# V first in block one, four V staging tiles, and the last two FFN blocks side by side in an attention-and-FFN kernel on eight cores

## The diff under test

It has five parts.

1. Block one computes V first, then Q, K, and V of block two; the weights are loaded in the order wv, wq, wk. The stores of V and its gather are issued between and right after the weight loads. The gather of later blocks is issued three slots later than before.
2. V has four staging tiles, not two; the space is that of two of the four `attT` buffers.
3. VectorE normalises the softmax right after the row maxima, and takes the residual and the statistics of the Wfc tiles later; half of the copies from PSUM to `attT` go to ScalarE. The attention has 148 slots.
4. The last two FFN blocks (6 and 7) are worked cycle by cycle side by side. The B products of block 7 run on GpSimd, with eight further tiles for the sums of block 7.
5. The last coupling of block 6 comes as columns straight from TensorE, as those of block 7 did, and the coefficients take fewer GpSimd instructions.

The diff, cut to its core:

```diff
+AV_ACT = (0, 1)
+R0 = [3] * 4 + [2] * 10 + [0] * 2
+NSLOT = 148
...
         elif r == 0:
-            for ch in (2 * p, 2 * p + 1):
-                add_dense("QKVV"[ch // 8], ch // 24, ch % 8, t)
+            for ch in range(sum(R0[:p]), sum(R0[:p + 1])):
+                add_dense("VQKV"[ch // 8], ch // 24, ch % 8, t)
...
+NC = [(n, c) for n in range(NB - 2) for c in range(3)] + [(n, c) for c in range(3) for n in (NB - 2, NB - 1)]
...
-    attT = at("attT", 4096, BF16, 164096)
+    attT = at("attT", 2048, BF16, 164096)
-    Vs = [at("Vs%d" % i, 1024, BF16, 205056 + 2048 * i) for i in range(2)]
+    Vs = [at("Vs%d" % i, 1024, BF16, o) for i, o in enumerate((205056, 207104, 168192, 170240))]
...
     scalar_program, evict:
-                if v >= 10:
-                    a.wait_ge(dVs[v % 2], 16 * (v // 2 - 2))
-                dst = Vp[v] if v < 8 else Vs[v % 2]
+                if v >= 8:
+                    a.wait_ge(dVs[v % 4], 16 * (b - 1))
+                dst = Vp[v] if v < 8 else Vs[v % 4]
...
     scalar_program, slots:
-            for i in d:
+            for i in d[:1]:
                 evict(i)
+            if 0 <= ut < NU and (t - LAG_FC) % 4 in AV_ACT:
+                evict_av(ut)
+            for i in d[1:]:
+                evict(i)
...
     vector_program, slots:
                 negmax(u)
+            if 0 <= u - 1 < NU:
+                normalise(u - 1)
+            for i in late[1:]:
+                residual(i)
+            if late:
+                statistics(DENSE[late[0]][1])
             for i in fc[:1]:
                 residual(i)
-            if 0 <= u - 1 < NU:
-                normalise(u - 1)
-            if 0 <= ut < NU:
-                evict_av(ut)
-            for i in fc[1:]:
-                residual(i)
-            if fc:
-                statistics(DENSE[fc[0]][1])
+            late = fc
...
+            if 0 <= ut < NU and (t - LAG_FC) % 4 not in AV_ACT:
+                evict_av(ut)
...
     vector_program, the last two blocks:
+        coupling(q)
+        cycle_two(NB - 2)
+        second_product(NB - 2, range(8))
+        final_v(j - 1)
+        coupling(q + 1)
+        cycle_two(NB - 1)
+        final_v(j)
+        final_v(j + 1)
+        coupling(q + 2)
+        cycle_three(NB - 2)
+        coupling(q + 3)
+        cycle_three(NB - 1)
         coupling_columns(0, 2)
...
     gpsimd_program:
+        def second_product_last():
+            n = NB - 1
+            g1 = G[n % 2][:, 0:512]
+            y, z = yY[n % 2], zZ[n % 2]
+            g.wait_ge(sM, 8 * SQ[n, 1] + 8)
+            for k in range(9):
+                if k < 8:
+                    g.wait_ge(sB, 8 * n + k - 1)
+                    g.tensor_tensor(tmv[k % 2][:, :], y[:, k * 512:(k + 1) * 512], g1, ALU.mult).then_inc(sMB, 1)
+                if k >= 1:
+                    g.wait_ge(sMB, 8 * n + k)
+                    g.tensor_tensor(z[:, (k - 1) * 512:k * 512], z[:, (k - 1) * 512:k * 512],
+                                    tmv[(k - 1) % 2][:, :], ALU.subtract).then_inc(sB, 1)
+
+        for n in range(NB - 2):
             coefficients(n)
+        second_product_last()
+        coefficients(NB - 2)
+        coefficients(NB - 1)
...
     sync_program:
-                src = bass.AP((dwq, dwk, dwv)[(i - 2) // 4], (i - 2) % 4 * 256, [[8192, 128], [1024, 8], [1, 256]])
+                src = bass.AP((dwv, dwq, dwk)[(i - 2) // 4], (i - 2) % 4 * 256, [[8192, 128], [1024, 8], [1, 256]])
             s.dma_start(F0[i % 4][:, :], src).then_inc(dF[i % 4], 16)
+            if i >= 10:
+                store_v(i - 10)
+        gather_v(0)
...
-            if 2 <= b < NB and p == 0:
+            if 1 <= b < NB and p == 3:
                 gather_v(b)
```

More of the change, by code:

```diff
@@ L28 @@
 LAG_FC = 19
-XSLOT = {LAG_FC + 4 * j + (4 if j < NT - 2 else 2): j for j in range(NT)}
-NSLOT = 147
+XSLOT = {LAG_FC + 4 * j + (4 if j < NT - 2 else 3): j for j in range(NT)}
+AV_ACT = (0, 1)
+R0 = [3] * 4 + [2] * 10 + [0] * 2
+NSLOT = 148
 QKV_ORD = {0: 0, 1: 1, 2: 2, 4: 3, 5: 4, 6: 5, 8: 6, 9: 7, 10: 8, 12: 9, 13: 10, 14: 11}
@@ L83 @@
     _last[_b] = _i
+NC = [(n, c) for n in range(NB - 2) for c in range(3)] + [(n, c) for c in range(3) for n in (NB - 2, NB - 1)]
+POS = {nc_: i for i, nc_ in enumerate(NC)}
+SQ = {nc_: i for i, nc_ in enumerate([nc_ for nc_ in NC if nc_[1] > 0])}
 def build_nc():
@@ L170, in build_nc @@
         (18944, 20992, 23040, 25088, 27136, 61440, 63488, 205056))]
+    A1z = [at("A1z%d" % i, 512, F32, 65536 + 2048 * i) for i in range(8)]
     G = [at("G%d" % i, 1536, F32, 49152 + 6144 * i) for i in range(2)]
@@ L385, in layer4, with columns @@
             mm.then_inc(sL4, 1)
-        def columns(c):
-            if c == 0:
+        def columns(n, c):
+            if (n, c) == (NB - 1, 1):
                 te.wait_ge(sEV, EVN[IDX[("Z", NB - 1, 7)]])
-            te.wait_ge(sH3, 2 * (3 * NB - 3 + c) + 2)
+            te.wait_ge(sH3, 2 * POS[n, c] + 2)
+            out = DB[2] if c == 0 else DB[0]
+            o = 32 if n == NB - 2 else c * 8
             for i in range(4):
                 for k in range(2):
-                    mm = te.matmul(DB[0][:, c * 8 + i * 2: c * 8 + i * 2 + 2],
+                    mm = te.matmul(out[:, o + i * 2: o + i * 2 + 2],
                                    h3[:, k * 512 + i * 128: k * 512 + i * 128 + 128],
@@ L436, in tensor_program @@
                 dense(i)
[L437 removed]
+            if t == NSLOT - 4:
                 dense(N_ATT_DENSE)
                 layer2(0, range(8))
[L441 removed]
+        for n in range(NB - 2):
             q = 3 * n
[L443 removed]
+            f = [IDX[("YZ"[i // 8], n + 1, i % 8)] for i in range(16)]
             if n > 0:
@@ L491, in tensor_program @@
             layer3(q + 2)
[L492 to L496, removed]
+            layer2(q + 3, range(8))
+            layer4(q + 2)
             for i in f[9:11]:
                 dense(i)
+        y = [IDX["Y", NB - 1, i] for i in range(8)]
+        z = [IDX["Z", NB - 1, i] for i in range(8)]
+        q = POS[NB - 2, 0]
+        dense(y[0])
+        layer3(q)
+        dense(y[1])
+        layer4(q)
+        for i in y[2:]:
+            dense(i)
+        layer2(q + 1, range(8))
+        dense(z[0])
+        layer3(q + 1)
+        layer2(q + 2, range(0, 4))
+        layer4(q + 1)
+        columns(NB - 1, 0)
+        layer2(q + 2, range(4, 8))
+        dense(z[1])
+        dense(z[2])
+        layer3(q + 2)
+        dense(z[3])
+        layer4(q + 2)
+        for i in z[4:]:
+            dense(i)
+        layer2(q + 3, range(8))
+        layer3(q + 3)
+        layer4(q + 3)
+        columns(NB - 1, 1)
+        layer2(q + 4, range(8))
+        layer3(q + 4)
+        columns(NB - 2, 2)
+        layer2(q + 5, range(8))
+        layer3(q + 5)
+        columns(NB - 1, 2)
     def scalar_program(a):
@@ L546, in evict_pt, with evict_av @@
             a.activation(PT[u % 2][:, :], TBh[:, 0:512], AF.Copy).then_inc(sPT, 1)
+        def evict_av(u):
+            j = u // 4
+            a.wait_ge(sAV, u + 1)
+            if u % 4 == 0 and j >= 2:
+                a.wait_ge(sDN, IDX[("FC", j - 2, 1)] + 1)
+            a.activation(bass.AP(attT, (j % 2) * 1024 + (u % 4) * 32, [[2048, 64], [8, 4], [128, 8], [1, 8]]),
+                         bass.AP(AVB, 0, [[512, 64], [128, 4], [8, 8], [1, 8]]), AF.Copy).then_inc(sAVe, 1)
+            a.activation(bass.AP(attT, 64 * 2048 + (j % 2) * 1024 + (u % 4) * 32,
+                                 [[2048, 64], [8, 4], [128, 8], [1, 8]]),
+                         bass.AP(AVB, 64, [[512, 64], [128, 4], [8, 8], [1, 8]]), AF.Copy).then_inc(sAVo, 1)
         def evict_x1(j):
@@ L652, in scalar_program @@
                 evict_x1(XSLOT[t])
-        for n in range(NB):
+        for n in range(NB - 2):
             q = 3 * n
-            f = [IDX[("YZ"[i // 8], n + 1, i % 8)] for i in range(16)] if n + 1 < NB else []
+            f = [IDX[("YZ"[i // 8], n + 1, i % 8)] for i in range(16)]
             prev = [4 * (n - 1) + i for i in range(3)] if n > 0 else []
-            more = n + 1 < NB
             if n > 0:
@@ L707, in scalar_program @@
             tanh(q + 1)
[L708 to L714, removed]
+            for k in range(3):
+                gelu_first(n + 1, k)
             for i in f[3:4]:
                 evict(i)
-            if more:
-                gelu_first(n + 1, 3)
+            gelu_first(n + 1, 3)
             gelu_next(q + 2, 0)
@@ L726, in scalar_program @@
             gelu_next(q + 2, 3)
-            if more:
-                gelu_first(n + 1, 4)
+            gelu_first(n + 1, 4)
             gelu_next(q + 2, 4)
@@ L732, in scalar_program @@
             gelu_next(q + 2, 5)
-            if more:
-                gelu_first(n + 1, 5)
+            gelu_first(n + 1, 5)
             gelu_next(q + 2, 6)
-            if more:
-                gelu_first(n + 1, 6)
+            gelu_first(n + 1, 6)
             gelu_next(q + 2, 7)
@@ L740, in scalar_program @@
                 evict(i)
```

(131 more changed lines are left out.)

183 lines of the change are left out of this document (97 added, 86 removed).

## The program it belongs to

```python
Q = (x @ Wq.T).reshape(b, s, 16, 64)          # K and V alike
scores = jnp.einsum('bshd,bstd->bsht', Q, K) / 8
out = jnp.einsum('bsht,bstd->bshd', softmax(scores), V).reshape(b, s, 1024)
x = layernorm(x + out @ Wfc.T)
out = x
for _ in range(3):
    tf = sigmoid(gelu(gelu(gelu(out @ w1) @ w2) @ w3) @ w4)
    coupling = 0.1 + adaptive_range * (0.7 * gf + 0.3 * tf - 0.5) * 2.0
    out = out + coupling * twist(out)         # o_r,o_i,p_r,p_i -> p_r,-p_i,-o_r,o_i
x = layernorm(x + out)
```

## The kernel as it stood

| | before |
|---|---|
| time, median of 3 runs | 1202.13 us (1197.24 to 1212.41) |
| the profiled execution, its time | 1201.87 us |
| its span on the slowest core | 1200.3 us (cores: 1181.6 to 1200.3) |
| TensorE matmul busy | 1043.0 us (87%) |
| VectorE, ScalarE, GpSimd busy | 746.9, 733.0, 164.1 us |
| mean granted TensorE clock | 0.954 |
| chain of work that ended last | TensorE 48%, VectorE 17%, issue 15%, DMA 13%, ScalarE 4% |

### One profiled run, no edit

How to read it: one execution, slowest core, us unless ns; L and a number is a source line. 1 busy time by engine, 2 the same in 40 slices (tenths; PEclk the granted TensorE clock), 3 DMA queues, 4 the chain that set the end, 5 groups by cost and what they waited for, 6 DMA issues and landing times.

```text
span 1200.3 us, 22081 instructions; the slowest of 8 cores (1181.6 to 1200.3 us)
## 1 busy us (share of the span) xinstructions
PE 1043.0 (87%) x5936; PEld 512.7 (43%) x5936; DVE 746.9 (62%) x1359; ACT 733.0 (61%) x1938; POOL 164.1 (14%) x385
## 2 busy tenths in 40 slices
PE   2774998999999999899999769999999999999852
PEld 0332554555555555455554434444444444444320
DVE  1311676776777777667778664746666575747495
ACT  0222665656656666466666554758676767776755
POOL 0000000000000000000001001041505040405063
PEclk9977999999999999899999879999999999999976
DMA  9998876676876764756737422030515151422225
GB/s 216 266 159 117 147 159 112 162 158 135 177 142 151 172 132 98 148 134 151 163 102 171 120 74 62 1 89 5 152 43 153 38 140 59 118 72 71 71 106 193
DMA packets 212900, 148.24 MB, mean 123 GB/s; under 512 B 132759, under 2 KB 190359, under 8 KB 211102
## 3 DMA queue, kind: packets, MB, share of 16 engines
q1 hardware_dynamic: 210414, 132.25, 45.6%
q0 software_dynamic: 2368, 14.58, 6.7%
HBM read 94.23 MB, written 50.37 MB: 120 GB/s over the span
## 4 chain that ended last, share of the span: by engine, by line
PE 48%; DVE 17%; issue 15%; DMA 13%; ACT 4%; DVEq 1%; SPq 1%; POOL 0%; ACTq 0%; POOLq 0%
PE D L338 31%; DMA v_scr<-Vs 5%; PE S L360 5%; DVE tmp L843 3%; PE AV L360 2%; PE T L360 2%; DVE Z L860 2%; PE T L268 2%; PE AV L283 2%; DMA v_scr<-Vp 2%; DVE st L807 2%; DVE s L801 2%; DMA F<-wk 1%; DVE Pn L777 1%; DMA F<-xT 1%
## 5 line engine op out<-in xcount | busy, mean ns | idle before, releaser
L508 ACT ACTIVATE Pe<-S,nm 128x128 bf16<-128x128 f32 x512 | 182.4, 377 | 117.5 <-DVE nm L767 116.6
L338 PE MATMUL D<-xT,w 128*128 128x512 bf16 x768 | 186.9, 383 | 0.6
L338 PE MATMUL D<-xT,wq 128*128 128x512 bf16 x512 | 123.5, 387 | 23.8 <-DVE wq L898 23.8
L360 PE MATMUL S<-h,w 128*128 128x512 bf16 x384 | 116.7, 386 | 23.8 <-ACT h L572 23.6
L338 PE MATMUL D<-wv,xT 128*128 128x512 bf16 x512 | 124.4, 390 | 10.7 <-DVE wv L898 10.7
L338 PE MATMUL D<-wfc,attT 128*128 128x512 bf16 x512 | 130.3, 401 | 1.1 <-DVE attT L788 1.1
L767 DVE TENSOR_REDUCE nm<-S 128x4 f32<-128x512 f32 x128 | 88.2, 689 | 62.1 <-PE S L255 61.3
L338 PE MATMUL D<-xT,wk 128*128 128x512 bf16 x512 | 119.8, 378 | 3.5 <-DVE wk L898 3.5
L546 ACT ACTIVATE PT<-T 128x512 bf16<-128x512 bf16 x128 | 78.1, 610 | 60.6 <-PE T L268 60.3
L338 PEld LDWEIGHTS D<-xT,w 128*128 128x128 bf16 x768 | 74.7, 98 | 92.0 <-issue 6.4
L508 ACT ACTIVATION_READ_ACCUMULATOR Pe<-S,nm 128x1 f32 x512 | 109.9, 215 | 0.0
(11 more groups left out here) (138 smaller groups left out, 1739.3 us busy)
## 6 DMA issues: line engine op xcount, KB each, us to landing
xr<-xr SPq DMA_DIRECT2D x32, 512.0 KB, 6.0
s_scr<-s SPq DMA_DIRECT2D x32, 512.0 KB, 3.9
sL<-s_scr SPq DMA_DIRECT2D x28, 512.0 KB, 4.9
out<-oT SPq DMA_DIRECT2D x28, 384.0 KB, 4.3
QX<-Qs SPq DMA_DIRECT2D x32, 256.0 KB, 4.1
V<-v_scr SPq DMA_DIRECT2D x128, 64.0 KB
x_scr<-x1T SPq DMA_DIRECT2D x32, 256.0 KB, 5.5
xT<-x_scr SPq DMA_DIRECT2D x32, 256.0 KB, 4.4
```

What stands on the lines that cost most here:

```text
L338: mm = te.matmul(out, l, r, start=(k == 0), stop=(k == 7))
L360: mm = te.matmul(L2B[m][:, :], w2[:, k * 512 + m * 128: k * 512 + m * 128 + 128], h1[q % 2][:, k * 512:(k + 1) * 512], start=(k == 0), sto ...
L508: ins = a.activation(Pe[u % 2][:, g * 128:(g + 1) * 128], S[u % 2][:, g * 128:(g + 1) * 128], AF.Exp, bias=nm[:, j:j + 1], scale=1.0, accu ...
```

## Timing with the edit

Faster: a run takes 4.0% less time than it did.

The changed kernel takes 1156.32 us (median of 4 runs, 1155.52 to 1157.74), the kernel before beside it 1203.7 us: a ratio of 0.9603, 95% interval 0.954 to 0.9666. The profiled execution took 1155.87 us, with a span of 1154.0 us on the slowest core; TensorE's matmuls are busy 1010.7 us (88%), VectorE 703.1, ScalarE 781.3, GpSimd 171.7 us.

A forecast was written before the change was run, and what follows sets the result against it. The prediction took TensorE to bound the attention and the FFN; gains of 15 (head) + 20 (attention) + 12 (tail) = 47 us off 1202 gave 1155 us, 8 times in 10 between 1130 and 1180.

The forecast's parts named there:

- The attention's term: Attention, 300 to 600 us: 15.5 us idle plus 6 clock loss, about 5.4 a block; 20 us gained over seven blocks.
- The staging part of that term: Attention: ScalarE waits for one of two V tiles each block, TensorE then for PT, 19.4 us; four tiles end it.
- The head's term: Head: V first removes the hole of about 21 us around TensorE's wait for V's gather; 15 us counted as gain.
- The prediction's caution: Head: V's traffic in front delays wk, K's shuffle and wfc, so not all of about 21 us goes; 15 counted.
- The tail's term: Tail: blocks 6 and 7 side by side, B products on GpSimd: up to 15.4 + 4 us; 12 us counted as gain.

## Afterwards

### Why the prediction was right in its sum and wrong in its terms

The prediction was 1155 us and the kernel takes 1156.3 us, but two of its three terms had the wrong sign and the third was too small by a factor of 3.5. By the stages of the two traces the head lost 14.3 us, the attention gained 69.9 and the FFN with the end lost 10.8. That makes 44.8 us by the stages of the profiled executions (47.4 by the medians of all runs), and the forecast 47 us came out by luck, because the errors cancelled.

**The main cause is VectorE's order in the attention's slots, with the half of the copies to attT given to ScalarE.** Put back together they lengthen the attention (first to last Wfc matmul) by 42.1 us of the 69.9, from 514.8 to 556.9; the order alone 34.3, the copies alone 4.7. Before, the next slot's row maxima stood on VectorE behind a residual and statistics of the Wfc tile. ScalarE, which needs them for the softmax's exps, waited for them 84.6 us from 160 to 600 us, 90.0 with order and copies put back, and 3.2 in the changed kernel. TensorE then waited for the normalised softmax: 25.8 us in all before, 22.6 with both put back, 3.6 now. With the order alone put back it waited for the transposed softmax instead, which ScalarE evicts behind the exps (18.1 us from 160 to 600 us). Four slots shrink from 18.05 to 16.96 us. The order's edit also moves the copies to attT, the first layernorm's output and its token sums, and what each of these moves is worth was not separated.

**The attention's term, "I count 20 us for seven blocks, leaving out the rest as waits for the softmax", is the step that failed there.** What was left out was the larger part. It was read from TensorE's idle time and clock alone, 15.5 + 6 us from 300 to 600 us; after the change TensorE is busy 298.15 us there at a clock of 1.00. The period of the pipeline would have told more. Four slots hold 8 dense tiles of 1.73 us, 12 groups of scores, transposes and products with V of some 0.225 us, and 0.45 us of transposes of the first layernorm's output: 17.0 us of matmuls in a period of 18.05, so 1.05 us in each four slots was lost to short waits, about 34 us over 128 slots. After the change the period is 16.96 us, that sum. And the page before named who was late: ScalarE's exps had waited 116.6 us in all for VectorE's row maxima, which the prediction left out.

```profile
L508 ACT ACTIVATE Pe<-S,nm 128x128 bf16<-128x128 f32 x512 | 182.4, 377 | 117.5 <-DVE nm L767 116.6
```

**The staging part of that term, ScalarE waiting for one of two V tiles, had about the right size and half the right cause.** With the old order and copies the attention takes 556.9 us with four tiles, 559.3 with two, and 576.0 with two and the store of s (the residual) back ahead of a V store on SyncE's queue. That is 19.1 us for the stall. On the old order it was that queue, 16.7 us, more than the tiles, 2.4 us; on the new order two tiles alone cost 15.4 us, although the store has its new place there. Four tiles with the store at its old place were not run, so it is not shown that the tiles by themselves would have ended the stall of the kernel before. The prediction didn't see the store's move at all. The last 8.7 us (576.0 to 584.7) were not isolated. One four-slot group of the last block takes 21.8 us in the trace of before and 16.1 us with order, copies and tiles put back. Ahead of it GpSimd, which had just issued six weight loads, stood still for 5.2 us in the middle of a layernorm's inverse deviation, and the changed kernel issues three of these loads later. That this is the cause is argued, not shown.

**The head's term, "this hole of about 21 us goes", counted 15 us of gain, failed.** The hole changed its owner: TensorE no longer waits for V's gather but 23.8 us for K's shuffle, and the first Wfc matmul comes 14.3 us later. The prediction's caution, that V's traffic in front delays K's shuffle, named the place, but not what did it: V's gather landing earlier released GpSimd's loads of Wfc and of the next x, 3 MB at 91.3 and 91.8 us (before, at 112.4 and 112.9), just as K's shuffle went out at 90.3:

```profile
91.25 0.53 POOL L1231 DMA_DIRECT2D wfc<-wfc  x1 [18.57 <-DMA V<-v_scr]
```

With those two loads held until K had landed, the wait was 11.1 us, the head 128.3 us and the kernel 1141.6 us. So the loads that V's gather let loose cost 15.9 us. Without them V first leaves the head 1.6 us shorter than before, which is not clear of the scatter between runs (143.3 to 146.2 us where the head was left alone): the hole did not go, as the wait for K's shuffle took over. The Trainium skill, page "DMA: Bandwidth & Descriptors", section "Queues, rings and completion order", says that a DMA engine takes turns between its queues, a packet at a time; the shuffle's landing, a median of 22.6 us beside the two loads and of 6.0 us without them, is in line with such sharing, though no run here shows the turns themselves.

**The tail's term, "block 6's work fills these gaps, and GpSimd takes the B products off VectorE", counted 12 us of gain, failed in both halves.** Before, TensorE was idle 15.4 of 40 us near the end; after, 16.9 of the 40 from 1080 to 1120. Side by side, the dense tiles of block 7 are all done by 1067 us, and what is left is VectorE's chain of both blocks, which TensorE can only wait for. And with the products on GpSimd each operation of VectorE beside them takes 1692 ns in place of 688. With them back on VectorE the FFN is 5.6 us shorter and as long as before (452.6 against 452.4 us): in this stage GpSimd cost 5.6 us, and side by side gave nothing. The prediction did say that GpSimd might be slower than VectorE; it had no price for VectorE being slowed by it. From the last layer-2 matmul to the end 5.0 us more are lost, where block 6's four output tiles now share three buffers just before the finish. Pieces of the chain of work that ended last in the changed kernel, start and us:

```profile
1118.82 0.68 DVE oT L1008
...
1120.46 8.18 DMA sL<-s_scr
...
1131.15 0.67 DVE oT L1008
...
1132.86 8.89 DMA sL<-s_scr
```

Two loads of 8.2 and 8.9 us, each waiting for a buffer that the tile before set free, stand on the path to the end, where before it was GpSimd's coefficients. No run isolated that, so this cause is argued, not shown.

### What to carry to other kernels

In a software pipeline where each engine works its list in order, let no operation that waits for this slot's late matmul stand ahead of the next slot's first step: moving a residual and its statistics behind the row maxima and the normalising, with the smaller steps that moved beside them, was worth 34 us in 128 slots, on an engine that was only 72% busy. When a transfer is made to land earlier, follow what its landing releases; here it let 3 MB of loads loose in front of a shuffle that TensorE was waiting for. And hold the period of a pipeline against the sum of its matmuls' own times, not against busy time alone, before a remainder is written off.

### What the hardware showed that was not expected

VectorE and GpSimd took turns. From 1071.6 to 1096.4 us of the changed kernel both work without a break on 128x512 f32 operands in SBUF, and VectorE's operations with two inputs there, 0.69 to 0.75 us by themselves, take up to 1.75 us, about as long as GpSimd's 1.55 to 1.67. The Trainium skill, page "SBUF — State Buffer", section "Who interferes with whom", says that a VectorE instruction with two inputs in SBUF contends with a GpSimd instruction that reads SBUF, and that the port pair they share is an exclusive lock; the trace agrees, and VectorE loses 1.0 us by each such operation. What GpSimd's operation on such a tile takes by itself no run shows. The small operations of GpSimd show the other side. Two of them in the changed kernel's timeline:

```profile
1102.11 0.65 POOL L1176 TENSOR_TENSOR ctmp<-ctmp 128x4 f32<-128x4 f32 x1
...
1110.55 0.20 POOL L1187 TENSOR_TENSOR ctmp<-gcol 128x4 f32<-128x4 f32 x1
```

VectorE stands idle for 7.34 us until 1112.44 us, and GpSimd's operation on 128x4 takes 0.20 us; at 1102.11 us, beside a working VectorE, one takes 0.65. So in this kernel work given to GpSimd was cheap where VectorE waited and dear where VectorE was the bound.
